# Key latents stationary in the value product, probabilities scaled by GpSimd and turned two steps after the scores

**Profiler page.** One profiled execution on the slowest core, in us unless ns is written; L12 is line 12 of the kernel. 1 busy time (PEld: TensorE's weight loads), 2 busy tenths in 40 slices (PEclk: granted clock), 3 DMA queues, 4 the chain that ended last, 5 costly groups with the idle time before them and its releaser, 6 DMA issues.

```text
span 264.8 us, 5090 instructions
## 1 busy us (share of the span) xinstructions
PE 221.6 (84%) x1637; PEld 196.9 (74%) x1644; DVE 204.2 (77%) x510; ACT 147.4 (56%) x327; POOL 85.4 (32%) x126
## 2 busy tenths in 40 slices
PE   1899992989999999799999999999999977934354
PEld 1677981879899899698898898889898966712232
DVE  2694543468969667998999999899989987989871
ACT  2366603634644539554945775495567549859131
POOL 1325441223423323434344333445333340111210
PEclk9999996899999999999999999999999999985557
DMA  6999990000000000000000000000000000000000
GB/s 210 265 217 236 348 375 17 0 0 2 0 2 0 0 4 1 2 1 0 4 20 0 0 19 1 0 0 20 0 0 0 22 0 0 20 0 2 21 20 28
DMA packets 11349, 12.31 MB, mean 46 GB/s; under 512 B 3936, under 2 KB 10336, under 8 KB 11104
## 3 DMA queue, kind: packets, MB, share of 16 engines
q1 hardware_dynamic: 10432, 11.44, 15.3%
q10 hardware_dynamic: 896, 0.61, 0.8%
HBM read 11.00 MB, written 1.05 MB: 45 GB/s over the span
## 4 chain that ended last, share of the span: by engine, by line
DVE 32%; PE 24%; issue 15%; SPq 11%; POOL 6%; DMA 4%; ACT 3%; DVEq 2%; POOLq 0%
SPq L344 11%; DVE qcat L1107 4%; PE bank_ff L891 4%; DMA b_bc<-in_L_ffn_b 4%; POOL h_small L430 3%; PE bank_pair L771 3%; PE bank_lat L872 3%; DVE h L1197 3%; DVE neg_max L1256 3%; DVE turned L1111 3%; PE bank_ff L920 2%; DVE z L1176 2%; DVE h L1166 2%; PE bank_prob L861 2%; DVE lat L1267 2%
## 5 line engine op out<-in xcount | busy, mean ns | idle before, releaser
L404 POOL TENSOR_TENSOR qcat<-qcat,turned 64x256 f32<-64x256 f32 x32 | 23.0, 720 | 106.5 <-DVE turned L1111 106.5
L623 ACT ACTIVATE prob_room<-bank_score,neg_max 128x128 f32<-128x128 f32 x128 | 36.5, 371 | 28.8 <-DVE neg_max L1256 28.5
L872 PE MATMUL bank_lat<-kvc,probT_room 128*128 128x65 f32 (+1 forms) x256 | 32.8, 271 | 3.5 <-ACT probT_room L613 3.5
L849 PEld LDWEIGHTS bank_score<-kcat,qcat 128*128 128x128 f32 x256 | 33.6, 192 | 2.3
L872 PEld LDWEIGHTS bank_lat<-kvc,probT_room 128*128 128x128 f32 x256 | 31.3, 193 | 5.0 <-ACT probT_room L613 5.0
L771 PE MATMUL bank_pair<-qcT,wcat 96*128 96x128 f32 (+1 forms) x256 | 34.8, 280 | 0.0
L849 PE MATMUL bank_score<-kcat,qcat 128*128 128x128 f32 (+1 forms) x256 | 33.7, 275 | 0.0
L1107 DVE TENSOR_TENSOR qcat<-bank_pair,cst 128x512 f32<-128x512 f32 x32 | 21.9, 684 | 14.0 <-PE bank_swap L774 14.0
L771 PEld LDWEIGHTS bank_pair<-qcT,wcat 96*128 96x128 f32 x256 | 32.0, 196 | 0.2 <-DVE wcat L1096 0.2
L604 ACT COPY latT<-bank_lat 128x256 f32<-128x256 f32 x32 | 11.8, 369 | 35.3 <-PE bank_lat L879 35.3
L406 POOL TENSOR_TENSOR qcat<-qcat,turned 64x256 f32<-64x256 f32 x32 | 30.5, 953 | 2.5
(11 more groups left out here) (162 smaller groups left out, 420.8 us busy)
## 6 DMA issues: line engine op xcount, KB each, us to landing
wo<-in_L_xattn_W_o SPq DMA_DIRECT2D x1, 2048.0 KB, 19.2
w_sb<-in_L_ffn_w SPq DMA_DIRECT2D x2, 1024.0 KB, 10.2
out_x<-y SPq DMA_DIRECT2D x8, 128.0 KB, 1.7
wuq<-in_L_xattn_W_uq SPq DMA_DIRECT2D x1, 768.0 KB, 10.9
ctx_all<-in_ctx ACTq DMA_DIRECT2D x2, 256.0 KB, 5.1
x_all<-in_x SPq DMA_DIRECT2D x2, 256.0 KB, 4.8
cst<-in_consts SPq DMA_DIRECT2D x1, 512.0 KB, 7.0
x_all<-in_x SPq DMA_DIRECT2D x1, 512.0 KB, 8.1
```

What stands on the lines that cost most here:

```text
L623: last = nc.scalar.activation(prob[:, k % 2, j, 0:kts * P], src[:, j, :], ACT.Exp, bias=neg_max[:, k % 2, j:j + 1])
L849: last = nc.tensor.matmul(bank[:, j * kts * P:(j + 1) * kts * P], qcat[:, k, hh // 2, hh % 2, :], kcat[:, b, hh % 2, 0:kts * P], start=Fal ...
L872: last = nc.tensor.matmul(bank_lat[:, j * (KVC + 1):(j + 1) * (KVC + 1)], probT[:, k % 2, kt, j, :], kvc1[:, b * KT + kt, :], start=(kt == ...
```

**Starting point.**

| | before |
|---|---|
| time, median of 3 runs | 267.58 us (265.24 to 270.92) |
| the profiled execution: time, span | 266.58 us, 264.8 us |
| granted TensorE clock, mean | 0.94 |
| TensorE matmul, weight loads | 84%, 74% busy |
| VectorE | 77% busy, 510 instructions |
| ScalarE | 56% busy, 327 instructions |
| GpSimd | 32% busy, 126 instructions |
| chain that ended last | VectorE 32%, TensorE 24%, issue 15%, queue of SyncE 11%, GpSimd 6% |

**Task.**

```python
kv_c = kv @ W_kvc                      # 64 latents per context row
q_c = q @ W_dq                         # q = layernorm(x)
q_nope, q_rope = q_c @ W_uq, rope(q_c @ W_qr)      # 16 heads of 128 and 64
k_nope, v = kv_c @ W_uk, kv_c @ W_uv
k_rope = rope(kv_c @ W_kr)
scores = (q_nope . k_nope + q_rope . k_rope) * scale
scores = where((k_ids <= seg_id) & (k_ids >= seg_id - 8), scores, -1e30)
attn = softmax(scores)
x = x + tanh(g_xattn) * ((attn @ v) @ W_o)

# feed-forward: bitlinear(x, w, b) = act_quant(rms_norm(x)) @ weight_quant(w).T + b
#   act_quant: scale = 127 / clip(max|x|, 1e-5) by row, round, clip
h = gelu(silu(bitlinear(layernorm(x), w1, b1)))    # width 1024
x = x + tanh(g_ffn) * bitlinear(layer_norm(h, ln_g, ln_b), w2, b2)
```

**Change tried.**

- The value product has the key latents (128 keys x 64) as its stationary operand and the turned probabilities of two heads as the moving one, so its result comes out already turned; the transpose of the latents and the division on VectorE are gone.
- The exponentials give their row sums (`accum_out`), VectorE inverts them one step later, and GpSimd multiplies the probabilities by them. In the narrow variant the probabilities are transposed two steps after the scores (one before), and have four buffers in place of two.
- Of the quantisation some one-column operations move to GpSimd or are dropped: its mean square, a floor for the scale, and the factor that scales the product back.
- `b1`, `g`, `lb` and `b2` are awaited at first use, not ahead of the main part.
- All eight tiles are written out, on each engine; the loops with register waits are gone.

The diff, cut to its core (a line `...` stands for what is left out; the removal of `known()`, the renames and the semaphore lists are left out):

```diff
-        prob = prob_room[:, :].rearrange("p (n h s) -> p n h s", n=2, h=GROUP)
+        prob_narrow = prob_room[:, :].rearrange("p (n h s) -> p n h s", n=2 * KT, h=GROUP)
+        prob_wide = prob_room[:, :].rearrange("p (n h s) -> p n h s", n=2, h=GROUP)
         probT = probT_room[:, :].rearrange("p (n t h s) -> p n t h s", n=2, t=KT, h=GROUP)
         neg_max = sb("neg_max", [P, 2, GROUP])
+        esum = sb("esum", [P, 2, GROUP])
         rsum = sb("rsum", [P, 2, GROUP])
-        lat = sb("lat", [P, 2, GROUP, KVC])
         latT = sb("latT", [P, PAIRS, P])
...
+        def turn_lag(kts):
+            return 2 if kts == 1 else 1
+        def prob_of(n, kts):
+            return prob_narrow[:, n % (2 * KT), :, :] if kts == 1 else prob_wide[:, n % 2, :, :]
+        def prob_slots(kts):
+            return 2 * KT if kts == 1 else 2
...
+            def floor_and_root(small_of, floor_ready):
+                link(small(small_of(FLOOR), small_of(MS), pos_half, ALU.pow))
+                nc.gpsimd.tensor_scalar(small_of(FLOOR), small_of(FLOOR), 1e-5 / QMAX, 1.0, ALU.mult, ALU.mult).then_inc(floor_ready, 1)
+                link(small(small_of(RRMS), small_of(MS), neg_half, ALU.pow))
 
...
             def root_hq(c):
 
                 pool.wait_ge(h_sumsq, c + 1)
                 link(small(hs(MS), hs(SQ), eps1, ALU.add))
-                small(hs(RRMS), hs(MS), pow_half, ALU.pow).then_inc(h_rrms, 1)
+                floor_and_root(hs, h_floor)
 
             def root_x(c):
                 pool.wait_ge(x_moments, c + 1)
-                small(xs(RRMS), xs(MS), pow_half, ALU.pow).then_inc(x_root, 1)
+                link(nc.gpsimd.tensor_scalar(xs(VAR), x_mv[:, 1:2], EPS, EPS, ALU.add, ALU.mult))
+                link(small(xs(MS), xs(VAR), x_mv[:, 1:2], ALU.add))
+                floor_and_root(xs, x_floor)
+            def dequantise(small_of, layer, deq, scale_ready, count, deq_ready):
+                pool.wait_ge(scale_ready, count)
+                nc.gpsimd.tensor_scalar(deq, small_of(YMAX), small_of(RRMS), wmean[:, layer:layer + 1],
+                                        ALU.mult, ALU.mult).then_inc(deq_ready, 1)
...
+            def normalise(f, k, kts):
+                n = step_no(f, k)
+                pool.wait_ge(rsum_done, n + 1)
+                p = prob_of(n, kts)
+                nc.gpsimd.tensor_tensor(p, p, rsum[:, k % 2, :].unsqueeze(2).broadcast_to([P, GROUP, kts * P]),
+                                        ALU.mult).then_inc(prob_scaled, 1)
...
+            def body(f, kts):
                 for k in range(STEPS):
-                    if not known(f) or step_no(f, k) + AHEAD < N:
+                    if step_no(f, k) >= 1:
+                        normalise(*behind(f, k, 1), kts)
+                    if step_no(f, k) + AHEAD < N:
                         add_rope_step(*ahead(f, k))
                     feed_forward(f, k)
...
                 n = step_no(f, k)
                 src = score_banks(k, kts)
                 act.wait_ge(max_done, n + 1)
-                if not (known(n) and n < 2):
-                    act.wait_ge(probT_ready, (n - 1) * kts)
+                if n >= prob_slots(kts):
+                    act.wait_ge(probT_ready, (n - prob_slots(kts) + 1) * kts)
+                if n >= 2:
+                    act.wait_ge(rsum_done, n - 1)
                 for j in range(GROUP):
-                    last = nc.scalar.activation(prob[:, k % 2, j, 0:kts * P], src[:, j, :], ACT.Exp,
-                                                bias=neg_max[:, k % 2, j:j + 1])
+                    last = nc.scalar.activation(prob_of(n, kts)[:, j, :], src[:, j, :], ACT.Exp,
+                                                bias=neg_max[:, k % 2, j:j + 1], accum_out=esum[:, k % 2, j:j + 1])
                 last.then_inc(exp_done, 1)
...
             def transpose_probs(f, k, kts):
                 n = step_no(f, k)
-                pe.wait_ge(exp_done, n + 1)
+                pe.wait_ge(prob_scaled, n + 1)
                 for kt in range(kts):
-                    if not (known(n) and n * kts + kt == 0):
+                    if n * kts + kt > 0:
                         pe.wait_ge(probT_copied, n * kts + kt)
                     for j in range(GROUP):
-                        last = nc.tensor.transpose(bank_prob[:, j * P:(j + 1) * P], prob[:, k % 2, j, kt * P:(kt + 1) * P], eye)
+                        last = nc.tensor.transpose(bank_prob[:, j * P:(j + 1) * P], prob_of(n, kts)[:, j, kt * P:(kt + 1) * P], eye)
                     last.then_inc(probT_ready, 1)
 
             def values(f, k, kts):
                 n = step_no(f, k)
                 b = f // TILES
                 pe.wait_ge(probT_copied, (n + 1) * kts)
-                if not (known(n) and n == 0):
+                if n > 0:
                     pe.wait_ge(latT_copied, n)
-                for j in range(GROUP):
-                    for kt in range(kts):
-                        last = nc.tensor.matmul(bank_lat[:, j * (KVC + 1):(j + 1) * (KVC + 1)], probT[:, k % 2, kt, j, :],
-                                                kvc1[:, b * KT + kt, :], start=(kt == 0), stop=(kt == kts - 1))
+                for kt in range(kts):
+                    for o in range(2):
+                        last = nc.tensor.matmul(bank_lat[o * KVC:(o + 1) * KVC, 0:2 * P].rearrange("p (j s) -> p j s", j=2),
+                                                kvc1[:, b * KT + kt, :], probT[:, k % 2, kt, o::2, :],
+                                                start=(kt == 0), stop=(kt == kts - 1))
                 last.then_inc(lat_ready, 1)
 
-            def transpose_lat(f, k):
-                pe.wait_ge(lat_done, step_no(f, k) + 1)
-                for j in range(2):
-                    last = nc.tensor.transpose(bank_lat[:, j * P:(j + 1) * P],
-                                               lat[:, k % 2, 2 * j:2 * j + 2, :].rearrange("p h c -> p (h c)"), eye)
-                last.then_inc(latT_ready, 1)
...
-            def feed_forward_mid(f, k):
+            def feed_forward_mid(f, k, lag):
+                if k == 2 and there(f, 1) and lag == 2:
+                    attn_out(f - 1, range(STEPS - 1, STEPS))
                 if k == 2 and there(f, 3):
                     transpose_h(f - 3, 0, z_done, 2 * (f - 1))
                 if k == 3 and there(f, 3):
                     transpose_h(f - 3, 1, x1_done, f)
 
-            def feed_forward_end(f, k):
+            def feed_forward_end(f, k, lag):
                 if k == 0 and there(f, 2):
                     up(f - 2)
                 if k == 1 and there(f, 1):
-                    attn_out(f - 1)
+                    attn_out(f - 1, range(STEPS + 1 - lag))
                 if k == 3 and there(f, 3):
                     down(f - 3)
...
                             scores(f, k, kts)
-                        if not known(f) or 2 <= n < N + 2:
-                            transpose_lat(*behind(f, k, 2))
-                        if not known(f) or 1 <= n < N + 1:
-                            transpose_probs(*behind(f, k, 1), kts)
-                        if not known(f) or n + AHEAD < N:
+                        if n >= lag:
+                            transpose_probs(*behind(f, k, lag), kts)
+                        if n + AHEAD < N:
                             project(*ahead(f, k))
                         if k == 0 and there(f, 2):
                             transpose_x(f - 2)
-                        feed_forward_mid(f, k)
-                        if not known(f) or 1 <= n < N + 1:
-                            values(*behind(f, k, 1), kts)
-                        feed_forward_end(f, k)
+                        feed_forward_mid(f, k, lag)
+                        if n >= lag:
+                            values(*behind(f, k, lag), kts)
+                        feed_forward_end(f, k, lag)
...
-            def quantise(src, small, layer, amax, root, count, deq, ready):
-                dve.wait_ge(root, count)
-                dve.wait_ge(dve_link, links["base"] + amax)
-                link(nc.vector.tensor_scalar(small(YMAX), small(AMAX), small(RRMS), 1e-5, ALU.mult, ALU.max))
-                nc.vector.tensor_scalar(deq, small(YMAX), 1.0 / QMAX, wmean[:, layer:layer + 1], ALU.mult, ALU.mult)
-                link(nc.vector.reciprocal(small(YINV), small(YMAX)))
-                link(nc.vector.tensor_scalar(small(QMUL), small(YINV), QMAX, small(RRMS), ALU.mult, ALU.mult))
+            def quantise(src, small, amax, floor, scale, count, ready):
+                dve.wait_ge(floor, count)
+                dve.wait_ge(dve_link, amax)
+                nc.vector.tensor_scalar(small(YMAX), small(AMAX), 1.0 / QMAX, small(FLOOR), ALU.mult, ALU.max).then_inc(scale, 1)
+                dve.wait_ge(scale, count)
+                link(nc.vector.reciprocal(small(QMUL), small(YMAX)))
                 nc.vector.tensor_scalar(src, src, small(QMUL), MAGIC, ALU.mult, ALU.add).then_inc(ready, 1)
...
```

(107 more changed lines are left out.)

110 lines of the change are left out of this document (55 added, 55 removed).

**Effect.** Run time went down by 5.9%.

The kernel after takes 251.56 us (median of 4 runs, 251.15 to 251.62) beside 269.0 us (median of 4, 265.24 to 270.92) of the kernel before: a ratio of 0.9413, 95% interval 0.9366 to 0.9461. Some executions run in a slower state, and this ratio, like those of the experiments on the kernel before, compares fast runs alone, so it is not the quotient of the two medians. The forecast was 249 us, 239 to 259.

A forecast was written before the change was run, and what follows sets the result against it. The prediction took TensorE's weight loads to bound the steady tiles. From 267.6 us it subtracted 13 for eight tiles, 5 for the start and 1 for the tail, giving 248.6, predicted as 249 us, range 239 to 259.

The forecast's parts named there:

- TensorE sets the pace of a steady tile: In steady tiles, 23.64 us each, TensorE's nearly gapless weight loads set the time, with VectorE nearly as full.
- The 1.6 us per steady tile: Gain forecast per steady tile: 1.2 us from TensorE plus 0.4 us from VectorE; eight tiles give 13 us.
- 1.2 us from TensorE: Per tile, four steps each save 0.3 us: no re-turning of latents and a cheaper value product.
- 0.4 from VectorE: Per tile, VectorE loses about 3 us of scaling and one-column operations, shortening TensorE's short stalls by 0.4 us.
- The value product: In each step, four passes of 256 columns at 0.23 us, about 0.93 us, replace 0.97 us of weight loads.
- Its scaling: GpSimd's scaling of 128x512 per step: about 1.44 us, 6 us per tile, off the path.
- the strongest way to the other side: GpSimd's scaling takes 3.3 us, GpSimd paces tiles at some 25.5 us, about 277 us; slower by over 2%: chance 0.06.
- The start: Before VectorE's first maximum, awaiting four vectors at first use hides most of 6.33 us idle: 5 us less.
- The tail: At the kernel's end, one transpose and some scalar steps go: 1 us less.

**Why the prediction was right in its time, and where its reason failed.**

The time fell from 269.0 to 251.56 us because VectorE no longer stood waiting before its first maximum and because the engine that set the pace got less to do: TensorE in the first tiles, VectorE in the steady ones. In the traces, 15.0 us apart, the start gave 4.9 us; from the first maximum to the second update of the residual, where TensorE paced, 8.7 us (6.5 and 2.2); the five tiles behind it, where VectorE's own queue had been full (21.68 us busy of 23.64, then 19.82 of 22.07), another 8.7 us; the end lost 7.35 us.

- **"TensorE sets the pace of a steady tile" was the step that failed.** The prediction took TensorE's weight loads to follow one another almost without a gap. They were busy 21.07 us of 23.64, less than VectorE's 21.68. With TensorE's transposes of the latents left out of the kernel before, 0.84 us of loads per tile, the tile stayed at 23.62 us. With VectorE's division narrowed instead, 0.63 us busy per tile, it fell to 23.12 us; with both, 23.12 us again. In a tile of the kernel before that began at 149.25 us the profile's chain of waits ran along VectorE without a break to 165.6 us, and TensorE had 1.5 us of the whole tile's chain. Of the 2 us in which VectorE was idle, 0.5 us was a wait for GpSimd; most of the rest awaited nothing that the profile shows, among it the loop's register work.

- **In the first tiles that step held.** From the first update of the residual to the second the chain lies on TensorE for 14.8 of 22.02 us in the kernel before and for 18.9 of 19.81 us in the kernel after. Leaving out TensorE's transposes in the kernel before shortened this tile to 20.99 us; in the kernel after 0.87 us of weight loads put back lengthened it to 20.68 us, and work put back on VectorE left it at 19.82 us.

- **The 1.6 us per steady tile came out (1.57) from other terms.** Forecast were 1.2 us from TensorE and 0.4 from VectorE, which was to lose about 3 us of work and lost 1.86. Of the causes tried singly in the kernel before, narrowing the division gave 0.52 us, and writing out the loops, which removes register work between VectorE's operations, 0.51 us. Whether these add, and what moving the quantisation's small operations to GpSimd gave, was not tried. VectorE's lead was small: with the division narrowed the chain already goes round all four engines, at 23.12 us. In the kernel after it does so at 22.07 us: VectorE 7.7 us, ScalarE 5.2, TensorE 4.6, GpSimd 4.5. What shortened that round from 23.12 to 22.07 us no run separates. With 1.00 us put back on VectorE the tile grew by 0.77 us; with 0.94 us of weight loads put back on TensorE by 0.23 us, as one of its four steps in a tile lies on this chain.

- **The value product was mis-sized.** Four passes of 256 columns were priced at 0.93 us, after the output product's 0.23 us each. They took 0.65 us: the two products write different halves of the partitions, and the trace has their passes start in pairs, 0.01 us apart. The Trainium skill, "TensorEngine Tiling (Array Packing)", Key Properties, says that different tiles of the array can work in parallel; the 0.65 us agree. It did not matter to the pace of a steady tile; in the tile after the first update, which TensorE paced, it helped to give 2.2 us where 1.2 was forecast for TensorE.

- **GpSimd did not set the pace, and only thanks to the second step, but it is on the path.** Its scaling was priced at 1.44 us from a 64x256 addition at 0.72; all 32 took 1.04 us, and GpSimd is busy 17.43 of 22.07 us per tile. So the strongest way to the other side, in which the scaling takes 3.3 us beside VectorE's long operations and GpSimd paces the tile, did not come. It was hardly put to the test: only the scaling that began at 97.19 us met VectorE's pass with two inputs of 1024 columns, for 0.36 us. With the transposes one step after the scores the same kernel took 379.69 us, TensorE waiting 100.7 us for the scaling. One scaling, two additions and the small operations of one quantisation lie on the chain of a steady tile, 4.5 us in the kernel after; in the kernel before GpSimd had 3.4 us of it.

- **The start was right.** Forecast 5 us; the first maximum came 4.88 us earlier, and with the wait put back the kernel took 256.84 us, 5.3 us more. That the pause also lowers the granted clock cost 0.9 us at most.

- **The first tile and a half gave 6.5 us, and the terms covered about 2.5.** From the first maximum to the first update 37.27 us became 30.81, where 1.6 us per tile were counted. TensorE's busy time there fell from 34.04 to 29.92 us, and the chain lies on TensorE for 30.1 of the 30.81 us. The granted clock (0.92 before, 1.00 after) is a small part, since with the wait put back the stretch took 31.69 us; without TensorE's turning, in the kernel before, it took 35.83 us. What made up the rest was not tried by itself.

- **The tail lost 7.35 us where 1 us less was forecast.** The prediction counted what leaves the end and not what the two-step order puts there: the probabilities of the last two steps are still to be transposed and used after the last scores. From the end of TensorE's last scores to the last update pass 12.3 us in the kernel before and 18.2 us in the kernel after. No run changes the order at the end alone, so this is read from the rows. The timeline of the kernel after:

```profile
207.03 0.13 DVE L1297 RECIPROCAL rsum<-esum 128x4 f32<-128x4 f32 x1
207.19 0.19 POOL L430 TENSOR_TENSOR h_small<-h_mv,eps 128x1 f32<-128x1 f32 x1 [4.20 <-DVE h_mv L1222]
...
207.98 1.04 POOL L485 TENSOR_TENSOR prob_room<-prob_room,rsum 128x512 f32<-128x512 f32 x1
209.07 0.71 PEld L895 LDWEIGHTS bank_prob<-cst,prob_room 128*128 128x128 f32 x4 [1.64 <-POOL prob_room L485]
...
212.90 4.74 PE L920 MATMUL bank_ff<-m_sb,latT 128*128 128x256 f32 x16
```

TensorE waits 1.64 us for GpSimd's last scaling, which stands 0.8 us behind a root of the feed-forward stage although the inverse of the row sums is ready at 207.16 us. The windows between the last two residual updates, before and after:

```profile
219.83:232.56 12.73, 10.39 (x67) 8.18 (x67) 11.15 (x33) 11.41 (x21) 1.32 (x3) 1.00 0.03 10
```

```profile
197.60:217.68 20.08, 14.28 (x72) 9.21 (x71) 9.57 (x27) 15.07 (x36) 6.00 (x11) 0.83 0.02 7
```

The granted clock is 0.83 in place of 1.00 in the mean: TensorE was busy 5.7 of the 11.4 us from 197.60 to 209.00, and from 209.07 to 215.00 the granted clock was 0.50, the lower level (1.2 GHz). The sixteen passes of the output product that began at 212.90 took 4.74 us; sixteen at a granted clock of 1.00 took 3.72 us in the kernel before.

That the sum came near is partly luck. Forecast were 19 us, and the traces lie 15.0 us apart: the first tile and a half gave 4 us and the six tiles to the seventh update 1 us more than was counted for them, the stretch behind them some 9 us less. Had the tail gone as forecast, the kernel would have come out some 9 us lower.

**What to carry to other kernels.**

Where two engines are both over 90% busy in a steady stretch (here TensorE's matmul 96%, VectorE 92%), the larger share need not pace it: follow the chain of waits through one period, and take a little work from each in turn; the distance between two like instructions answers within a tenth of a microsecond where the whole time is too noisy. Ask it for each stretch by itself, since the answer changes: here TensorE paced the first tiles and VectorE the steady ones. When work moves to a slower engine, count the steps that hide it (here the second step was worth 128 us, the lower clock of the slow kernel included), and then count the same steps at the end of the kernel, where nothing is left to hide them. A wait for data that is used only later costs most of its length where the waiting engine paces the start (4.1 to 4.9 of 6.33 us here).

**What the hardware showed that was not expected.**

GpSimd and VectorE slow each other. The timeline of the kernel after, GpSimd's additions beside VectorE's pass with two inputs of 1024 columns and apart from it:

```profile
164.24 1.28 DVE L1230 SCALAR_TENSOR_TENSOR h<-z,h_mv,g_bc 128x1024 f32<-128x1024 f32 x1
...
164.41 1.69 POOL L406 TENSOR_TENSOR qcat<-qcat,turned 64x256 f32<-64x256 f32 x1 [0.21 <-DVE turned L1141]
...
170.33 0.72 POOL L406 TENSOR_TENSOR qcat<-qcat,turned 64x256 f32<-64x256 f32 x1
...
177.49 0.72 POOL L408 TENSOR_TENSOR qcat<-qcat,turned 64x256 f32<-64x256 f32 x1
...
177.63 0.73 DVE L1252 TENSOR_SCALAR xl<-x_all,x_mv 128x256 f32<-128x256 f32 x1
```

An addition of 0.72 us takes 1.69 us beside that pass, and VectorE's subtraction, 0.34 us in the kernel before, takes 0.73 us beside an addition. The Trainium skill, "GPSIMD Engine Reference", Key points, says that the two share interfaces to the memory and contend when VectorE has two such inputs or runs in a two-port mode; the row of the pass agrees with the first, and whether the subtraction runs in such a mode no run here shows. The scalings took 1.04 us every time, also the one that met the pass; there the pass took 1.44 us in place of 1.28.

The row sums that ScalarE gives with its exponentials cost a read of 0.21 us each (128 of them, 26.4 us), but these partly overlap: the four exponentials of a step took 1.14 us before and, with their reads, 1.50 us after (163.80 to 165.30).
